# A two-layer decoder on one core: the zeroing of the banded operands moves from the start of the banded stage into the two stages before it

## The edit

The five zeroings and the refinement of the first banded norm leave the start of `pool_banded`, and statistics and normalisation leave the start of `dve_banded`. GpSimd now zeroes `QBD` when its part of the time mixing is over. At the start of the linear stage it zeroes `bKT`, `PB` and the groups of `VW` from 12 up, then refines the first linear norm, then zeroes the first 12 groups of `VW` once the weights that lie there have been taken (`prep_free`), and signals. VectorE takes the statistics of the first banded batch in the linear step that has no batch following, and normalises it in the next step, ahead of the residual adds of that step. The tiles of the linear stage and the row of zeros for the sorted rows get other places in `scr`, so that nothing overlaps.

```diff
@@ dve_banded
-            ch.fresh()
-            ln_stats(dve, ch, st, 0)
-            normalise_x(0)
             st.over(dve, step)
@@ pool_banded
-            ch.fresh()
-            ln_newton(pool, ch, st, 0)
-            for t in (QBD, bKT, VW, PB[0], PB[1]):
-                ch.done(pool.memset(t, 0.0))
-            pool.sem_inc(zero_keys, 1)
             st.over(pool, step)
@@ linear stage
-        lin_x = [area(scr, at, TT, D) for at in (0, 3072)]
+        lin_x = [area(scr, at, TT, D) for at in (11072, 12096)]
-        fp8_tmp = area(scr, 2048, 2 * KT_D, P)
+        fp8_tmp = area(scr, 13120, 2 * KT_D, P)
@@ dve_linear, step
                 if following:
                     ln_stats(dve, ch, lin_norm, s + 1)
+                elif own:
+                    ln_stats(dve, ch, banded, 0)
+                else:
+                    if before:
+                        for t in range(TT):
+                            ln_apply(dve, banded, 0, t).then_inc(banded.xn_ready, 1)
                 if behind:
@@ pool_linear
+            for t in (bKT, PB[0], PB[1], VW[:, 12:, :, :]):
+                ch.done(pool.memset(t, 0.0))
             ch.fresh()
             ln_newton(pool, ch, lin_norm, 0)
+            pool.wait_ge(prep_free, 3 * KT_D + 1)
+            ch.done(pool.memset(VW[:, 0:12, :, :], 0.0))
+            pool.sem_inc(zero_keys, 1)
@@ pool_linear, behind the batches
             over_batches(pool, batch)
+            ch.fresh()
+            ln_newton(pool, ch, banded, 0)
@@ experts
-        zeros = area(scr, 6656, ROW)
+        zeros = area(scr, 3136, ROW)
@@ program of GpSimd
             pool_attention(pool, ch, causal)
+            ch.fresh()
+            pool.wait_ge(causal.x_done, NT)
+            ch.done(pool.memset(QBD, 0.0))
             stage_over(pool, 1)
```

## What the kernel has to compute

```python
def _layernorm(x, axis=-1, eps=1e-05):
    m = jnp.mean(x, axis=axis, keepdims=True)
    v = jnp.var(x, axis=axis, keepdims=True)
    return (x - m) / jnp.sqrt(v + eps)

def _local_mask(w, n):                      # _L1_attn_ref: w = WINDOW = 8
    i = jnp.arange(n)[:, None]
    j = jnp.arange(n)[None, :]
    d = jnp.abs(i - j).astype(jnp.float32)
    in_win = (j >= i - w) & (j < i + w)
    return jnp.where(in_win, (w - d / 2.0) / w, 0.0)
...
x = x + _L0_attn_ref(_layernorm(x), L0_attn_W_qkv, L0_attn_W_o)          # causal attention
x = x + _L0_xattn_ref(8, 256, 512, time_decay, time_first, _layernorm(x), ctx_2048)   # time mixing (wkv)
x = x + _L0_ffn_ref(_layernorm(x), L0_ffn_weight)                        # linear, both operands through fp8 blocks
x = x + _L1_attn_ref(_layernorm(x), L1_attn_qkv_w, L1_attn_proj_w, L1_attn_proj_b)    # banded attention, 32 heads
x = x + _L1_xattn_ref(...)                                               # cross attention, int8
x = x + _L1_ffn_ref(...)                                                 # routed experts
```

## The kernel as it stood

| what | us or share |
|---|---|
| time, median of 3 (lowest to highest) | 2505.57 (2504.89 to 2507.59) |
| the profiled execution's own time; its span | 2508.92; 2506.8 |
| TensorE (PE) busy over the span | 2196.1 (88%) |
| VectorE (DVE) busy | 1754.1 (70%) |
| ScalarE (ACT) busy | 1202.0 (48%) |
| GpSimd (POOL) busy | 666.8 (27%) |
| granted TensorE clock, 715 to 737 us | 0.92 |
| granted TensorE clock, 737 to 756 us (TensorE busy 0.00 us) | 0.61 |
| granted TensorE clock, 756 to 766 us (TensorE busy 7.88 us) | 0.72 |
| granted TensorE clock, 766 to 780 us | 1.00 |

### Profiler output for the unedited kernel

How to read it: one execution, slowest core, us unless ns; L and a number is a source line. 1 busy time by engine, 2 the same in 40 slices (tenths; PEclk the granted TensorE clock), 3 DMA queues, 4 the chain that set the end, 5 groups by cost and what they waited for, 6 DMA issues and landing times.

```text
span 2506.8 us, 35603 instructions
## 1 busy us (share of the span) xinstructions
PE 2196.1 (88%) x11480; PEld 1695.8 (68%) x11480; DVE 1754.1 (70%) x2731; ACT 1202.0 (48%) x2230; POOL 666.8 (27%) x876
## 2 busy tenths in 40 slices
PE   5999999992668999999579999974499999999997
PEld 3666666651326778887348878864388888888885
DVE  3467777778763666666455767434399999999996
ACT  2444444440534333433223343311388888888884
POOL 1022111112431101000121211013335555545453
PEclk9999999985789999999789999755699999999998
DMA  5000000000600000000053333134313331333110
GB/s 215 1 1 9 8 8 8 8 9 9 265 1 13 13 14 16 12 13 19 13 106 81 86 81 89 23 159 165 103 42 131 145 137 65 121 143 126 53 42 8
DMA packets 85461, 160.60 MB, mean 64 GB/s; under 512 B 39482, under 2 KB 64314, under 8 KB 81152
## 3 DMA queue, kind: packets, MB, share of 16 engines
q1 hardware_dynamic: 68448, 113.75, 14.6%
q0 software_dynamic: 11312, 35.55, 3.9%
q10 hardware_dynamic: 5616, 10.23, 1.4%
HBM read 98.51 MB, written 33.18 MB: 53 GB/s over the span
## 4 chain that ended last, share of the span: by engine, by line
PE 75%; DVE 11%; POOL 5%; issue 4%; ACT 3%; DMA 1%; SPq 1%; DVEq 0%; ACTq 0%; POOLq 0%; PEldq 0%
PE ps L679 22%; PE ps L2377 8%; PE ps L2379 8%; PE ps L2378 8%; PE ps L1129 4%; PE ps L1448 3%; PE ps L755 3%; PE ps L729 3%; PE ps L1151 2%; PE ps L1460 1%; DVE small L1684 1%; PE ps L715 1%; PE ps L2372 1%; PE ps L685 1%; POOL sorted_rows L2237 1%
## 5 line engine op out<-in xcount | busy, mean ns | idle before, releaser
L2491 DVE TENSOR_TENSOR ring<-W,ring 128x1024 fp32r<-128x1024 f32 x390 | 467.2, 1244 | 30.6 <-ACT ring_last L2451 19.1
L2451 ACT CAST ring<-W 128x1024 fp32r x390 | 397.6, 1052 | 124.5 <-PE ps L2379 114.4
L679 PE MATMUL ps<-scr,W 128*128 128x256 f32 (+1 forms) x1408 | 335.3, 382 | 9.9 <-DVEq L1746 4.1
L679 PEld LDWEIGHTS ps<-scr,W 128*128 128x128 f32 (+1 forms) x1408 | 249.5, 187 | 45.7 <-DVEq L1746 6.0
L679 PE MATMUL ps<-W,scr 128*128 128x512 f32 x512 | 241.4, 615 | 5.1 <-DVEq L1746 2.1
L2377 PE MATMUL ps<-ring,rows_turned 128*128 128x512 f32 x546 | 217.2, 398 | 6.4 <-DVE ring L2491 6.4
L542 POOL TENSOR_TENSOR small<-small 128x2 f32<-128x2 f32 x144 | 40.0, 278 | 680.1 <-DVE small L535 672.6
L2379 PE MATMUL ps<-ring,rows_turned 128*128 128x512 f32 x546 | 214.5, 393 | 0.0
L2378 PE MATMUL ps<-ring,rows_turned 128*128 128x512 f32 x546 | 214.3, 392 | 0.0
L2535 POOL TENSOR_SCALAR scr<-scr,cst 128x512 f32<-128x512 f32 x38 | 134.5, 3540 | 201.5 <-ACT scr L2434 201.4
L679 PEld LDWEIGHTS ps<-W,scr 128*128 128x128 f32 x512 | 95.8, 196 | 105.7 <-issue 96.2
(11 more groups left out here) (295 smaller groups left out, 4698.5 us busy)
## 6 DMA issues: line engine op xcount, KB each, us to landing
W<-in_w SPq DMA_DIRECT2D x16, 2048.0 KB, 11.9
W<-in_wo SPq DMA_DIRECT2D x8, 2048.0 KB, 17.4
sorted_rows<-scr POOLq DMA_DIRECT2D x1, 10062.0 KB, 44.3
rowb<-sorted_rows ACTq DMA_DIRECT2D x39, 256.0 KB, 2.7
query_rows<-q_high SPq DMA_DIRECT2D x64, 128.0 KB, 3.0
key_rows<-k_high SPq DMA_DIRECT2D x64, 128.0 KB, 3.2
W<-in_w_qkv SPq DMA_DIRECT2D x2, 3072.0 KB, 12.9
W<-in_ctx_t SPq DMA_DIRECT2D x8, 512.0 KB, 3.6
```

Of the source, the lines that this page charges most:

```text
L679: last = pe.matmul(o, w(k), x(k), start=(k == 0), stop=(k == KT_D - 1))
L2451: act.copy(ring[slot][:, 0, :], chunk_of_weights(off[c >= UPS], c)).then_inc(ex["chunk_high"], 1)
L2491: dve.tensor_tensor(ring[slot][:, 1, :], chunk_of_weights(off[c >= UPS], c), ring[slot][:, 0, :].bitcast(F32), ALU.subtract).then_inc(ex[" ...
```

## Measured

About level: a run takes 0.48% less time than it did.

| | median us (lowest to highest) | ratio to before, 95% interval |
|---|---|---|
| before | 2505.57 (2504.89 to 2507.59) | 1 |
| after | 2494.24 (2491.48 to 2496.05) | 0.9952 (0.994 to 0.9964) |

The change makes the kernel faster by 11.3 us by the medians, and by 9 to 15 us by the interval. The execution profiled after the change took 2491.48 us, the shortest of its five; its span is 2489.7 us, 17.1 us less than the span profiled before, so that pair of traces differs by more than the medians do.

What follows compares the result with a forecast made beforehand. Between linear and banded stage a serial chain, not throughput, was taken to bind the kernel. Terms -18.5 (chain), -1.5 (clock), +6 (late linear start) and +0.3 (large zeroing) sum to -13.7 us, so 2492 us, range 2486 to 2499.

Steps and rivals of the forecast that it cites:

- The chain leaves the seam: Between linear and banded stage: TensorE starts banded transposes near 737.6 instead of 756.06 us, minus 18.5 us.
- VectorE's time for the statistics in the last linear steps is free: Last linear steps: statistics moved there fit where VectorE waits for TensorE anyway; no cost was counted.
- The clock: TensorE behind the seam: without the gap, 7.9 us of busy time could shrink by some 2 us, 1.5 counted.
- The linear stage starts late: Start of linear stage: zeroing ahead of refinement adds 4.6 us, a hold of the normalisation 1.5; plus 6, nothing absorbs it.
- The large zeroing under the reciprocals: End of time mixing: the 6.92 us zeroing at 616.3 lies under 6.59 us of reciprocals, plus 0.3 us.
- The step it hung on: End of time mixing: VectorE's 6.59 us of reciprocals were taken not to be held by GpSimd's zeroing.
- The strongest case for no gain: Reciprocals held 6.92 us, linear stage losing 12 us, no clock gain: 2506 us; slower was given 0.02.

## Review

### Why the prediction was right

The prediction was 2492 us, in a range from 2486 to 2499; the kernel took 2494.24 us. The main cause of the gain is the one it named: a serial chain of statistics, refinement and zeroing stood at the seam, between the last linear residual add and the first banded transposes, TensorE stalled 19.42 us on it, and with the chain gone the stall is 0.78 us. Point by point:

- **The chain leaves the seam: -18.5 us forecast, -18.63 us in the traces.** Each link counted, nearly in full. With only the normalisation moved, the stall was 14.21 us, of which zeroing filled 12.66, and the kernel took 2501.83 us (ratio 0.9983); with only the zeroings moved it was 6.88 us, filled with statistics, refinement and normalisation, and the kernel took 2501.26 us (ratio 0.9979). Neither half alone gives the gain; in the stall they take off 5.21 and 12.54 us.
- **VectorE's time for the statistics in the last linear steps is free.** It was forecast so, since VectorE waits there for TensorE, and from the first linear rounding pass to the last residual add the stretch took 93.04 us after and 92.88 us before.
- **The clock: 1.5 us forecast, 2.15 us in the traces.** The term was a little too small. From the first banded transposes to the first matmuls 512 wide it took 13.39 us before and 11.24 us after, and 13.75 us in each of three kernels that kept a stall of 7 or 14 us. So in these traces the clock's share came only when the seam was closed whole, and a stall of 6.9 us cost as much of it as one of 19. After the change the clock read 0.92 in the last linear steps, as before, and full rate behind the seam (us, length, busy us of PE, PEld, DVE, ACT, POOL, granted clock, DMA share, GB/s):

```profile
723.00:745.00 22.00, 18.12 (x50) 8.35 (x49) 11.19 (x21) 6.92 (x20) 5.21 (x12) 0.92 0.00 1
745.00:757.00 12.00, 9.29 (x42) 7.19 (x43) 0.85 (x2) 7.12 (x18) 2.50 (x2) 1.00 0.00 0
```

  With only the zeroings of `bKT`, `VW` and `PB` put back, a stall of 6.91 us, the granted clock was 0.74 in the stall and 0.64 in the ten us behind it; both lie between the two levels, 1.2 and 2.4 GHz, so each of these windows holds some of both. The Trainium skill, *TensorE: Matmul & The Clock Gate*, section *Part 1: The HAM clock gate*, says that "the default state is throttled, and activity releases the throttle"; these traces agree: behind that stall the clock was back at 1.00 from 756 us on.
- **The linear stage starts late: +6 us forecast, +5.46 us in the traces, 5.62 us of it left at the end of the stage.** It was built from 4.6 us of zeroing ahead of the refinement and 1.5 us of hold; the zeroing took 4.55 us and the hold 1.01 us. That nothing absorbs it was right. With the zeroings of `bKT`, `VW` and `PB` alone put back in the seam, the linear stage started 5.39 us earlier and the seam lasted 6.12 us longer: what they save at the seam they nearly cost at the linear start, and the 2.51 us of slow matmuls behind the stall are most of what moving them buys.
- **The large zeroing under the reciprocals: +0.3 us forecast, +0.01 us in the traces.** The step it hung on, that reciprocals are not held by GpSimd, was taken for granted in the prediction and is now shown: 6.59 us with and without the zeroing. The strongest case for no gain needed them to be held for 6.92 us, and does not occur. One reading was off without harm: the zeroing was put behind VectorE's last long addition, at 616.3 us, but that addition lasted until 617.28 in the kernel before, and in the kernel after the zeroing began 1.1 us before its end; it took 3.07 us in both.

What decides between held and not held shows in the operations. Beside a zeroing, `TENSOR_SCALAR` was held (1.00 us became 2.01, and with the refinement put ahead of the linear zeroings 0.17 became 1.49), while a reduction, a reciprocal and the norm statistics were not. Beside a GpSimd `TENSOR_TENSOR` of 3.06 us VectorE's `TENSOR_TENSOR` of 128x1024 took 3.07 us, where the next two of its size took 1.23 and 1.22; it ended 1.08 us behind GpSimd's, although the zeroing of `QBD` had begun, and 1.08 us behind it without that zeroing. The Trainium skill, *SBUF — State Buffer*, section *SBUF: two separate sides*, states this as an exclusive lock on the port pair that VectorE and GpSimd share, taken by VectorE for operations in a two-port mode, and for those with two SBUF inputs only against a GpSimd operation that reads SBUF. The traces agree on the second part: that addition has two SBUF inputs, was stretched beside a multiplication that reads SBUF and not by a zeroing, which reads nothing. That `TENSOR_SCALAR` ran in a two-port mode here, and the others did not, fits the holds but is not seen in any trace.

The sum of the traces, -15.2 us from the end of the time mixing to the banded matmuls, is larger than the -11.3 us between the medians and lies just outside the measured interval (9 to 15 us). The rest of the program, with the same work but for the zeroing of `QBD`, took 1732 to 1742 us behind that stretch and 631 to 635 us ahead of it in six traces, one of each kernel. Such differences are as large as the gap. Behind the stretch they lie in the matmuls: the same 8472 of them were busy for 1564.6 us in the shortest trace and 1575.1 in the longest; why is not shown. So it is in part luck that the forecast sum of -13.7 us came within 2.4 us of the medians; what bears the forecast out are its terms.

What the prediction did not see is that the late linear start was partly avoidable. With the refinement put ahead of the zeroings, the linear stage started 3.14 us earlier than with the change as it is, and the kernel took 2487.86 us (ratio 0.9922, 0.9909 to 0.9935). That is some 7 us better than the change as it is by the two ratios; only the 3.14 us are shown to come from the order.

### What to carry to other kernels

A setup task that stands between two stages costs nearly its full length on every engine that waits for it, and so does each link behind it; read that length as the idle time in front of the next stage's first instruction. When it is moved, ask for each piece what stands right behind it in the new place: under work of another engine that it does not hold up it is free (6.92 us under reciprocals), ahead of a small operation on the chain it costs its full length again (4.55 us ahead of the refinement). Put the operation that others wait for first, and close the seam whole, since here a stall of 6.9 us left TensorE's clock as low behind it (0.64) as one of 14.2 us did (0.66), and one of 0.78 us left it at 1.00.

### What the runs showed of the hardware that was not expected

- A stall of TensorE of 6.9 us at the seam cost 2.5 us of slow matmuls behind it (13.75 against 11.25 us), no less than one of 14.2 us (13.75), and more than the 19.4 us one of the kernel before (13.39), in one trace of each kernel.
- VectorE's `TENSOR_SCALAR` on 128x8 elements took 1.49 us instead of 0.17 while a zeroing ran, and a reduction of 128x1024 beside the same zeroings its usual 1.22: being small did not spare an operation the hold, nor did being large bring it.
